# Tiles of 32 weight columns for the projections and turns of an attention block

## What was changed

Each matmul with 128 weight columns becomes four with 32 weight columns each, which write four groups of 32 partitions; the transposes become matmuls with the identity as the moving operand. The second half of the middle scores moves ahead of the output projection and the turn of x1.

```diff
                 for t in range(T):
-                    mm = pe.matmul(M[:, t * PROJ:(t + 1) * PROJ], xT_in[p][:, t * 128:(t + 1) * 128], w_proj[:, :],
-                                   start=True, stop=True)
+                    for c in range(4):
+                        at = t * 128 + 32 * c
+                        mm = pe.matmul(M[32 * c:32 * c + 32, t * PROJ:(t + 1) * PROJ], xT_in[p][:, at:at + 32], w_proj[:, :],
+                                       start=True, stop=True)
...
+            def in_four_tiles(bank, to, weights, at, moving):
+
+                for c in range(4):
+                    mm = pe.matmul(bank[32 * c:32 * c + 32, to:to + 128], weights[:, at + 32 * c:at + 32 * c + 32], moving[:, :],
+                                   start=True, stop=True)
+                return mm
...
                 for r in range(R):
-                    mm = pe.transpose(bank[:, r * 128:(r + 1) * 128], o_sb[:, r * 128:(r + 1) * 128], ident[:, :])
+                    mm = in_four_tiles(bank, r * 128, o_sb, r * 128, ident)
...
-                    mm = pe.transpose(bank[:, t * 128:(t + 1) * 128], heads[:, t, :], ident[:, :])
+                    mm = in_four_tiles(bank, t * 128, heads[:, t, :], 0, ident)
...
-                    mm = pe.matmul(bank[:, t * 128:(t + 1) * 128], headsT[:, t * 128:(t + 1) * 128], w_out[:, :],
-                                   start=True, stop=True)
+                    mm = in_four_tiles(bank, t * 128, headsT, t * 128, w_out)
...
-                    mm = pe.transpose(bank[:, t * 128:(t + 1) * 128], x1[:, t, :], ident[:, :])
+                    mm = in_four_tiles(bank, t * 128, x1[:, t, :], 0, ident)
...
                 middle_half(b, p, 8, 0)
+                middle_half(b, p, 8, 1)
                 if not first:
                     output_projection(b - 1)
                     if not second:
                         turn_x1(b - 2)
-                middle_half(b, p, 8, 1)
                 weigh(b, p, 2)
```

## The computation

```python
q = (x @ Wq.T).reshape(bsz, seqlen, H, HD).transpose(0, 2, 1, 3)
k, v = ...                      # 4 heads for 16 query heads, v gated by a sigmoid
q = _rms_norm(q); k = _rms_norm(k)
q = _apply_rotary(q, cos, sin); k = _apply_rotary(k, cos, sin)
...
a1 = _causal_attn(q1, k1, v1, scale, mask)
a2 = _causal_attn(q2, k2, v2, scale, mask)
y = jnp.concatenate([a1 - lp * a2, a1 + lp * a2], axis=-1)
attn = y.transpose(0, 2, 1, 3).reshape(bsz, seqlen, dim) @ Wo.T
x = _layernorm(x + attn)
```

## Baseline

| | |
|---|---|
| time, median of three runs | 253.66 us (253.24 to 254.02) |
| time of the profiled execution | 253.4 us |
| its span in the profile | 251.6 us |
| TensorE matmul busy | 231.0 us (92%) |
| ScalarE busy | 217.5 us (86%) |
| VectorE busy | 210.3 us (84%) |
| TensorE weight loads busy | 126.0 us (50%) |
| chain that ended last, share of TensorE | 76% |
| granted TensorE clock, mean | 0.988 |

### Profiler output for the unedited kernel

One profiled execution on the slowest core, in us unless ns is written; L12 is line 12 of the kernel. 1 busy time (PEld: TensorE's weight loads), 2 busy tenths in 40 slices (PEclk: granted clock), 3 DMA queues, 4 the chain that ended last, 5 costly groups with the idle time before them and its releaser, 6 DMA issues.

```text
span 251.6 us, 10812 instructions
## 1 busy us (share of the span) xinstructions
PE 231.0 (92%) x4238; PEld 126.0 (50%) x4238; DVE 210.3 (84%) x799; ACT 217.5 (86%) x316; POOL 49.4 (20%) x95
## 2 busy tenths in 40 slices
PE   6669999999989999999999999898989999998980
PEld 3333555655736557466465575464633322223970
DVE  3899998999998999999999999832634797999992
ACT  3486989999989999999999999898857779876884
POOL 8010120211311113112211131120110000000672
PEclk9997999999999999999999999999999999999997
DMA  5306164154573534515615514341201655570145
GB/s 120 93 1 87 44 149 114 42 128 89 124 101 93 125 88 120 125 35 136 146 38 125 140 49 104 90 103 16 73 0 44 143 109 128 125 167 3 42 126 167
DMA packets 58255, 23.60 MB, mean 94 GB/s; under 512 B 42960, under 2 KB 56176, under 8 KB 58224
## 3 DMA queue, kind: packets, MB, share of 16 engines
q1 hardware_dynamic: 57936, 23.16, 40.7%
q10 hardware_dynamic: 288, 0.02, 0.1%
HBM read 4.96 MB, written 2.10 MB: 28 GB/s over the span
## 4 chain that ended last, share of the span: by engine, by line
PE 76%; DVE 10%; ACT 5%; issue 4%; DMA 2%; POOL 0%; ACTq 0%; DVEq 0%
PE O L659 12%; PE O L646 11%; PE S L776 9%; PE M L429 5%; PE M L694 4%; PE S L527 4%; PE S L517 3%; PE M L680 3%; PE S L572 3%; PE S L548 3%; PE O L666 3%; PE S L817 3%; DMA qk<-parts 2%; PE S L786 2%; ACT h L1045 2%
## 5 line engine op out<-in xcount | busy, mean ns | idle before, releaser
L955 ACT ACTIVATE probs_late<-S 128x1024 f32<-128x1024 f32 x64 | 62.3, 1031 | 6.5 <-PE S L548 5.1
L955 ACT ACTIVATE probs_past<-S 128x1024 f32<-128x1024 f32 x64 | 62.2, 1031 | 0.2
L646 PE MATMUL O<-probs_past,values 128*32 128x512 f32 x256 | 35.0, 617 | 4.2 <-DVE qk L1258 2.2
L1636 POOL TENSOR_TENSOR mixed<-values,own 128x120 f32<-128x120 f32 x32 | 15.8, 514 | 91.2 <-DVE values L1265 91.2
L659 PE MATMUL O<-probs_late,mixed 128*32 128x128 f32 x512 | 26.5, 279 | 0.0
L1511 DVE SCALAR_TENSOR_TENSOR cY<-coup,ratio,Y 128x256 f32<-128x256 f32 x48 | 21.0, 480 | 5.8 <-ACT coup L1054 5.0
L659 PE MATMUL O<-probs_late,values 128*32 128x128 f32 x512 | 25.8, 273 | 0.0
L776 PE MATMUL S<-X,cn_w 128*128 128x512 f32 x48 | 25.0, 627 | 0.0
L429 PE MATMUL M<-w_proj,xT_in 128*128 128x224 f32 x64 | 18.0, 407 | 3.1 <-issue 3.1
L955 ACT ACTIVATE probs_middle<-S 128x1024 f32<-128x1024 f32 x16 | 16.9, 1054 | 0.0
L1045 ACT ACTIVATE h<-S,cn_b 128x1024 f32<-128x1024 f32 x12 | 13.4, 1114 | 2.9 <-PE S L776 2.5
(11 more groups left out here) (174 smaller groups left out, 527.0 us busy)
## 6 DMA issues: line engine op xcount, KB each, us to landing
Y<-X SPq DMA_DIRECT2D x48, 128.0 KB, 2.3
xT_in<-in_xT SPq DMA_DIRECT2D x16, 128.0 KB, 2.6
x_res<-in_x SPq DMA_DIRECT2D x16, 128.0 KB, 2.3
out<-result SPq DMA_DIRECT2D x16, 128.0 KB, 1.9
qk<-parts SPq DMA_TRANSPOSE x16, 4.1
future_in<-in_future SPq DMA_DIRECT2D x1, 176.0 KB, 3.0
w_o<-in_w_o SPq DMA_DIRECT2D x2, 64.0 KB, 2.7
cn_w<-in_cn_w SPq DMA_DIRECT2D x2, 64.0 KB, 2.1
```

Of the source, the lines that this page charges most:

```text
L646: mm = pe.matmul(O[32 * g:32 * g + 32, :], values[p][:, 0, g, s, at:at + 32], probs_past[:, s, g, :], start=m == 0, stop=False)
L955: act.activation(dst, S[TILE_BUFFER[n]][:, :, :], ACT.Exp).then_inc(exp_done[n], 1)
L1636: last = pool.tensor_tensor(mixed[p][:, :, :, :, at:at + OUTROW].rearrange("p k g s d -> p k (g s) d"), values[p][:, t, :, :, PAD:PAD + OU ...
```

## On the chip

The kernel now needs 4.3% more time.

The kernel after takes 264.33 us (median of seven runs, 263.91 to 265.62), the kernel before 253.57 us in the seven runs beside it: a ratio of 1.0428 with a 95% interval of 1.0396 to 1.046, slower. The profiled execution of after took 265.62 us, the longest of the seven, so its span differs from that of before by 12.2 us where the medians differ by 10.8. In the stretch from 60 to 160 us the granted clock is 1.00 in both, so the clock explains nothing there.

The account below looks back on a forecast made before the run. Three nearly full engines, with a ScalarE-TensorE loop of about 10.0 us setting the period; costlier turns less projection and switch savings gave about 0.15 us more per batch, 2 us in about 14 batches: 255.7 us, range 252.4 to 258.8.

Parts of the forecast that it names:

- the sum: Steady attention batch: all costs and savings together make about 0.15 us more per batch, 2 us in about 14 batches.
- a loop through ScalarE's late exponentials and TensorE: Steady attention: TensorE's work from middle scores to late scores, between ScalarE's exponentials, sets the period of about 10.0 us.
- the price of the four output turns: Output turns: two passes instead of a transpose's one, 0.66 less the tail to 0.88 us, some 0.4 us more.
- a semaphore wait of 0.1 us: Middle scores: joining the halves brings their own semaphore wait into the open, about 0.1 us, and spares a switch.
- The credits: Savings: projection 0.07 to 0.2 us, output projection about 0.07, fewer array/tile changes perhaps 0.1 at each of three places.
- the hoped-for 0.1 us: TensorE's changes between whole array and tiles: fewer of them may give 0.1 us back at each of three places.

## Review

### Why the prediction was wrong

The prediction was 255.7 us with a range up to 258.8; measured were 264.33. The direction was right, the size was off by a factor of five. The step that failed is the sum, "about 0.15 us more per batch, in about 14 batches 2 us": a steady batch costs 0.44 us more, and the batches are not all alike. The two profiled spans differ by 12.2 us: 6.6 are the longer steady batch, 3.5 are lost in the early and last batches, whose code runs for the first time or only once, 2.0 lie behind the attention. The main cause, that of the 6.6 us, is a loop through VectorE and TensorE that the prediction did not follow: into it the change put the second middle half, which the prediction priced at 0.1 us, and the second passes of the turns of heads and x1.

**The loop that was followed was not the only one.** The prediction followed a loop through ScalarE's late exponentials and TensorE, and put the price of the four output turns at about 0.4 us. That price was right: from the start of the turn to the next scores it is 1.01 us instead of 0.59, because a transpose is one pass and the matmul with the identity two. With the output turn alone in tiles the steady batch rose from 10.02 to 10.30 us. But with the output turn put back to transposes in the kernel after, the batch stayed at 10.45 us. A second loop, of VectorE and TensorE, had become as long: VectorE works for 7.05 us from the residual sum to the scaled heads without a pause, then TensorE needs 3.42 us from the heads to the turn of x1, for which the next sum waits. Before, VectorE was idle at that sum for 0.4 us in six batches together; after, for 0.6 us in each.

The turn of the heads stands in this second loop, and the prediction's sum has no term for it. From its start to the next scores it takes 0.57 us after the change (110.44 to 111.01) instead of 0.37 before:

```profile
104.14 0.20 PEld L687 LDWEIGHTS M<-ident,heads 128*128 128x128 f32 x2 [0.84 <-DVE heads L1317]
104.51 0.24 PEld L527 LDWEIGHTS S<-qk 32*128 32x128 bf16 x16 [0.17 <-issue]
```

**The joined middle halves were priced at a semaphore wait of 0.1 us.** The wait is 0.29 us, and the move's real price is the place: the second half now stands ahead of the output projection and the turn of x1, on which VectorE depends. Four kernels in which the output turn is whole tell the parts of this loop apart. The steady batch is 10.02 us before the change, 10.15 with the halves joined and no tile added (VectorE waits 0.3 us a batch, and the kernel takes 255.43 us), 10.09 with the projections and the smaller turns in tiles and the halves apart, and 10.45 with both. So neither alone does much and the two together do all of it: each takes up slack that the other would have had. That is the main cause of the longer steady batch; the output turn, in the other loop, would by itself be enough for most of it. Over fifteen intervals 0.44 us are the 6.6 us, the largest share of the loss.

**The credits brought nothing.** The projection did become shorter (0.94 instead of 1.02 us), and between the two groups of past scores around weighing and projection TensorE needs 2.53 us instead of 2.72. Some 0.11 us of this lie in the weighing ahead of the projection, which a whole-array matmul no longer follows: there the hoped-for 0.1 us, which no row of the trace had shown, did come. But the next weighing then waits for ScalarE's copy of the previous output, which ends at 106.76 us while the weighing starts at 106.86, and the loop through VectorE does not hold the projection at all. A saving counts only in the loop that sets the period.

**All batches were taken as alike, and instructions as free.** The change makes 324 matmuls of 244 in a batch, with as many weight loads, and TensorE's stream is written out for four batches before its loop. In four early intervals, up to the end of the loop's first pass, the stream runs dry, for 0.65 to 1.50 us in one place a batch, three times in the midst of a group that waits for nothing: intervals of 11.4 to 11.7 us instead of 10.45. Each time TensorE goes on 2.3 to 2.7 us after the start of a 16 KB transfer on the instruction queue; in the steady passes, from 84 to 165 us, that queue moved a single transfer and there is no such hole. Beginning the loop two batches later, with the same work, made six long intervals of four; its median is 1.6 us higher. Kernels with up to 273 matmuls a batch lose less than 1 us there, one of them with two passes in every turn; those with 295 and more lose 2.8 to 4.2 us. The early and last batches carry 3.5 us of the 12.2 beyond their steady share. With the output turn whole and the middle halves apart the steady batch is nearly that of before, 10.09 us, and the kernel still takes 260.22: these waits, and the stretch behind the attention, are why.

**The stretch behind the attention was left out.** There the last batch's turns stand in a row with little beside them. The turn of its heads starts 8.06 us after the last middle exponential instead of 6.16, which is nearly all of the 2.0 us that this stretch is longer; its output turn takes 1.08 instead of 0.60 us and the turn of x1 next to it 0.62 instead of 0.38, and the copy of O ahead of them starts 0.8 us later, behind a torn group in the weighing. In the kernel before:

```profile
177.08 1.07 ACT L955 ACTIVATE probs_middle<-S 128x1024 f32<-128x1024 f32 x1
...
180.86 0.60 PE L680 MATMUL S<-ident,o_sb 128*128 128x128 f32 x4
...
183.24 0.38 PE L687 MATMUL S<-ident,heads 128*128 128x128 f32 x2
```

and after:

```profile
187.29 1.05 ACT L963 ACTIVATE probs_middle<-S 128x1024 f32<-128x1024 f32 x1
...
191.99 1.08 PE L676 MATMUL S<-ident,o_sb 128*32 128x128 f32 x32
...
195.35 0.64 PE L676 MATMUL S<-ident,heads 128*32 128x128 f32 x16
```

The Trainium skill, page "TensorEngine Tiling (Array Packing)", section "Gotcha 2: Feature Incompatibilities", lists column tiling as mutually exclusive with the transpose mode for FP32 input. By that rule the tiles and the second pass come together; the trace agrees in so far as the output turns left 480 records in 15 batches, two for each of the 16 tiles of a batch, where the transposes left 60. No run here shows whether a turn in tiles can be had with one pass.

Three things stay open. That TensorE waits for its instructions in the holes is borne out by their place, by the loop that began later and by the transfers; why most transfers leave no hole, and why the first two intervals, whose code also runs for the first time, are not long (10.58 and 10.30 us), is not shown. The kernel after with only the middle halves apart was not run, so whether it would stand at 10.30 us, as the output turn alone, is not shown. And writing out fewer batches was not tried.

### What to carry to other kernels

Where three engines are nearly full, look for every loop that closes over a batch, also those through an engine that isn't first on the list of waits: undoing one cause can change nothing while another holds the same period. Work moved within one engine's order is free only if nothing behind it is awaited elsewhere. And a finer cut of the same work multiplies instructions: count them for the code that runs once, not only for the loop.

### What the runs showed of the hardware

TensorE's stream can run dry in the midst of a group: seven of eight weight loads came 1.1 us after the first, with no semaphore between them, while in the loop's later passes a group of eight came in 0.24 us. At all four holes of the early batches, and at two more with the loop begun later, TensorE went on 2.3 to 2.7 us after the start of a 16 KB transfer on the instruction queue (46.70 after 44.38, 82.43 after 79.91, 91.82 after 89.45). The rate that suffices in the loop (324 matmuls and as many loads in 10.45 us) was not reached in first passes, where the same batch took 11.4 to 11.7 us.

Two f32 passes of an identity matmul over the whole array are not cheaper than four tiles of 32 columns with two passes: four turns took 1.09 us against 1.01, and 0.59 as transposes. On the whole array the eight loads of these turns are spread over 0.97 us, beside matmuls of 1.16 us; in tiles 28 of the 32 loads take 0.81 us, beside matmuls of 1.08.
